# Padded sorted rows, three gating groups, six input buffers, and two shared batches ahead of the route

**Trace summary.** How to read it: one execution, slowest core, us unless ns; L and a number is a source line. 1 busy time by engine, 2 the same in 40 slices (tenths; PEclk the granted TensorE clock), 3 DMA queues, 4 the chain that set the end, 5 groups by cost and what they waited for, 6 DMA issues and landing times.

```text
span 2582.6 us, 41564 instructions
## 1 busy us (share of the span) xinstructions
PE 2382.4 (92%) x13138; PEld 2024.4 (78%) x13138; DVE 1627.7 (63%) x3756; ACT 1115.7 (43%) x2658; POOL 621.8 (24%) x520
## 2 busy tenths in 40 slices
PE   6999999999999999777989679999999999778896
PEld 5888888888888888656777458888888888656775
DVE  7555555555555555753445648888888888854446
ACT  4444444444444444422222136666666666522231
POOL 1111111111111111240211024444444444350220
PEclk9999999999999999888999789999999999898998
DMA  4424242424242424277655000000000000176655
GB/s 157 168 87 168 86 167 85 167 85 167 85 167 85 167 86 147 77 128 180 217 200 192 13 9 10 17 9 17 9 17 9 17 9 25 51 123 170 234 196 216
DMA packets 104881, 272.46 MB, mean 105 GB/s; under 512 B 8576, under 2 KB 9016, under 8 KB 100688
## 3 DMA queue, kind: packets, MB, share of 16 engines
q1 hardware_dynamic: 83056, 214.94, 23.9%
q0 software_dynamic: 11360, 37.30, 6.3%
q10 hardware_dynamic: 10368, 18.95, 2.4%
HBM read 128.69 MB, written 142.48 MB: 105 GB/s over the span
## 4 chain that ended last, share of the span: by engine, by line
PE 83%; DMA 6%; DVE 6%; POOL 2%; ACT 1%; issue 1%; SPq 1%; ACTq 0%; DVEq 0%; POOLq 0%
PE bank L73 25%; PE bank L74 24%; PE bank L75 24%; PE bank L303 5%; DMA stage_pt_hi<-sorted_x 4%; DMA sorted_x<-rows,pos 2%; PE bank L1199 2%; DVE x L1557 1%; POOL sorted_x L1585 1%; DVE stats L136 1%; DMA stage_vw_lo<-sorted_x 1%; PE bank L197 1%; DVE xT_lo L175 1%; PE bank L1213 1%; PE bank L1170 1%
## 5 line engine op out<-in xcount | busy, mean ns | idle before, releaser
L606 DVE SCALAR_TENSOR_TENSOR x<-bank,inv,x 128x512 f32<-128x512 f32 x512 | 361.9, 744 | 173.0 <-PE bank L75 170.9
L73 PE MATMUL bank<-xT_hi,w_hi 128*128 128x512 f32 x880 | 364.8, 415 | 70.1 <-DMA w_lo<-split_w 32.6
L616 DVE TENSOR_TENSOR hq_lo<-bank,hq_hi 128x512 fp32r<-128x512 f32 (+1 forms) x320 | 201.4, 637 | 279.5 <-ACT hq_hi L528 107.3
L74 PE MATMUL bank<-xT_lo,w_hi 128*128 128x512 f32 x880 | 358.9, 408 | 0.0
L75 PE MATMUL bank<-xT_hi,w_lo 128*128 128x512 f32 x880 | 353.6, 402 | 0.0
L494 ACT ACTIVATE s<-s,top 128x128 f32<-128x128 f32 (+3 forms) x512 | 282.0, 552 | 153.9 <-DVE top L598 153.9
L73 PEld LDWEIGHTS bank<-xT_hi,w_hi 128*128 128x128 f32 x880 | 171.7, 195 | 112.2 <-issue 40.6
L560 ACT ACTIVATE hq_hi<-bank 128x512 fp32r<-128x512 f32 x128 | 76.7, 599 | 387.5 <-PE bank L75 387.5
L73 PE MATMUL bank<-wo_hi,hq_hi 128*128 128x512 f32 (+1 forms) x576 | 232.4, 403 | 0.7 <-DVE xT_lo L175 0.7
L74 PE MATMUL bank<-wo_lo,hq_hi 128*128 128x512 f32 (+1 forms) x576 | 228.5, 397 | 0.0
L75 PE MATMUL bank<-wo_hi,hq_lo 128*128 128x512 f32 (+1 forms) x576 | 227.4, 395 | 0.0
(11 more groups left out here) (271 smaller groups left out, 5773.7 us busy)
## 6 DMA issues: line engine op xcount, KB each, us to landing
sorted_x<-blank SPq DMA_DIRECT2D x48, 1542.0 KB, 10.9
arena<-split_w SPq DMA_DIRECT2D x16, 2048.0 KB
split_w<-arena SPq DMA_DIRECT2D x48, 512.0 KB, 3.1
stage_pt_hi<-sorted_x ACTq DMA_DIRECT2D x48, 257.0 KB, 3.2
raw<-dram_wr SPq DMA_DIRECT2D x24, 512.0 KB, 5.8
w_raw<-dram_wa SPq DMA_DIRECT2D x16, 512.0 KB, 3.6
arrived<-routed_y SPq DMA_DIRECT2D x8, 1024.0 KB, 8.7
stage_vw_lo<-sorted_x ACTq DMA_DIRECT2D x24, 257.0 KB, 3.0
```

What stands on the lines that cost most here:

```text
L73: nc.tensor.matmul(out, hi, mov_hi, start=first, stop=False)
L74: nc.tensor.matmul(out, hi, mov_lo, start=False, stop=False)
L606: nc.vector.scalar_tensor_tensor(out=xt, in0=m.bank[6 + t % 2][:, :], scalar=m.inv[:, b, t:t + 1], in1=xt, op0=ALU.mult, op1=ALU.add).then ...
L616: return nc.vector.tensor_tensor(out, bank, hi.bitcast(F32), ALU.subtract).then_inc(done, 1)
```

**Timings so far.**

- time, median of 3 runs (range): 2593.08 us (2591.13 to 2594.33)
- the profiled execution: time, span: 2584.21 us, 2582.6 us
- TensorE matmul / weight load busy: 92% / 78%
- VectorE, ScalarE, GpSimd busy: 63%, 43%, 24%
- mean granted TensorE clock: 0.966
- chain that ended last: TensorE, DMA, VectorE, GpSimd: 83%, 6%, 6%, 2%

**Reference program.**

```python
# x: 4 x 512 x 512, 8 experts of hidden size 256, 2 chosen for each token; the shared expert has hidden size 512
xf = layernorm(x).reshape(-1, D)                      # 2048 tokens
top_logits, top_idx = jax.lax.top_k(xf @ gate_w, 2)
top_gates = jax.nn.softmax(top_logits, axis=-1)
gates = jnp.sum(one_hot(top_idx, E) * top_gates[..., None], axis=1)
h = gelu(jnp.einsum('nd,edh->neh', xf, w1) + b1)
routed = jnp.einsum('ne,ned->nd', gates, jnp.einsum('neh,ehd->ned', h, w2) + b2)
shared = gelu(xf @ shared_w1 + shared_b1) @ shared_w2 + shared_b2
x = x + routed + shared
```

**Change tried.**

- A sorted row is 528 floats (2112 bytes) instead of 514 (2056); the tail is the token's number, its choice and zeros.
- The gate works in three groups, of 8, 4 and 4 tiles, instead of two of 8.
- Sorted rows are loaded into six buffers instead of three. Both halves of the rows to be scattered lie in the arena (the first half in slot 0, the second in slot 1); slot 0 is loaded with weights after the first half is scattered, slot 1 after the second.
- The up-weights for batches B and B + 1 are loaded into `pt_hi`, `pt_lo` after attention. Batch B + 1 and all of `down(B)` now come before the route; batches B + 2 and B + 3 stay behind it.

```diff
-ROW = D + 2
-GROUPS = 2
-GT = TOKENS // GROUPS
+ROW = D + 16
+STARTS = [0, 2 * NT, 3 * NT, TOKENS]
+GROUPS = len(STARTS) - 1
+GT = 2 * NT
...
+def group(q):
+
+    return STARTS[q + 1] - STARTS[q], slice(STARTS[q], STARTS[q + 1])
...
-RING = 3
+RING = 6
+Y_RING = 3
...
     def up(v, b, j):
+        w = (m.pt_hi, m.pt_lo) if v in (B, B + 1) else m.w
         for k in range(KD):
-            if b == 0 and j == 0 and k == 0:
+            if v in (0, B + 2) and j == 0 and k == 0:
                 pe.wait_ge(f.w1_in, 32 * (SHARED * L + v // B + 1))
+            if v == B and j == 0 and k == 0:
+                pe.wait_ge(f.w1b_in, 32 * (L + 1))
...
     logits(3)
+    pe.wait_ge(f.y_added, NT * (s0 + 2))
+    rank(1)
     up(2, 2, 0)
     turn_logits(3)
     up(2, 2, 1)
     up(3, 3, 0)
-    pe.wait_ge(f.y_added, NT * (s0 + 2))
-    rank(1)
+    pe.wait_ge(g.placed, GROUPS * L + 2)
+    rank(2)
     up(3, 3, 1)
-    down(2, (0, 1, 2, 3), placed=2)
+    down(2, (0, 1, 2, 3), placed=3)
 
     up(B, 0, 0)
     up(B, 0, 1)
     down(3, (0, 1, 2, 3))
+    up(B + 1, 1, 0)
+    up(B + 1, 1, 1)
+    down(B, (0, 1, 2, 3))
     turn(0)
     turn(1)
-    down(B, (0, 1))
+    down(B + 1, (0, 1, 2, 3))
...
         if i:
             route_down(i - 1, before)
-        else:
-            down(B, (2, 3))
         turn_hidden(i)
         before = slot
-    up(B + 1, 1, 0)
-    up(B + 1, 1, 1)
-    route_down(TILES - 1, before)
-
     up(B + 2, 2, 0)
     up(B + 2, 2, 1)
-    pe.wait_ge(rt.y_out, i0 + TILES)
-    down(B + 1, (0, 1, 2, 3))
+    route_down(TILES - 1, before)
+
     up(B + 3, 3, 0)
     up(B + 3, 3, 1)
+    pe.wait_ge(rt.y_out, i0 + TILES)
     down(B + 2, (0, 1, 2, 3))
     down(B + 3, (0, 1, 2, 3))
...
     def scatter(i):
-        if i % GT == 0:
-            pool.wait_ge(g.placed, GROUPS * L + i // GT + 1)
-            pool.wait_ge(g.tagged, TAGS * L + (TAGS - 1 if i == 0 else TAGS))
+        if i in STARTS:
+            q = STARTS.index(i)
+            pool.wait_ge(g.placed, GROUPS * L + q + 1)
+            pool.wait_ge(g.tagged, GROUPS * L + q + 1)
...
     sp.wait_ge(a.av_done, B * H)
+    load_split(sp, ws, 2 * E + 2, whole, (m.pt_hi[:, 0:1024], m.pt_lo[:, 0:1024]), f.w1b_in)
     sp.wait_ge(m.bias_stored, 48)
     if L:
-        sp.wait_ge(rt.combined, 2 * TOKENS)
         sp.wait_ge(rt.w_ready, 48 * E)
+    sp.wait_ge(rt.scattered[0], 32 * GT * (L + 1))
     load_slot(0)
-    sp.wait_ge(f.up_done, KH * (s0 + B))
-    load_split(sp, ws, 2 * E + 2, whole, [t[:, 0:1024] for t in m.w], f.w1_in)
     sp.wait_ge(rt.tables_out, TABLES_OUT * (L + 1))
-    sp.wait_ge(rt.scattered, 32 * TOKENS * (L + 1))
+    sp.wait_ge(rt.scattered[1], 32 * GT * (L + 1))
     for i in range(RING):
+        if i == 2:
+            sp.wait_ge(f.up_done, KH * (s0 + B + 2))
         block = sp.value_load(m.tab[0:1, R_AT + i:R_AT + i + 1], min_val=0, max_val=BLOCKS - 1)
         load_rows(sp, m, rt, xs_d, i, block)
-    sp.wait_ge(n.turned, NT * (B * r + B))
     sp.wait_ge(rt.w_ready, 48 * (E * L + 1))
     load_slot(1)
+    load_split(sp, ws, 2 * E + 2, whole, [t[:, 0:1024] for t in m.w], f.w1_in)
```

More of the change, by code:

```diff
@@ L98, in count_constants @@
 def count_constants(nc, pool, m):
-    nc.gpsimd.memset(m.blank[:, 0:D], 0.0).then_inc(m.zeros_set, 1)
-    nc.gpsimd.memset(m.picked[:, GT, :], 0.0).then_inc(m.count_set, 1)
+    nc.gpsimd.memset(m.blank[:, :], 0.0).then_inc(m.zeros_set, 1)
+    nc.gpsimd.memset(m.picked[0][:, GT, :], 0.0).then_inc(m.count_set, 1)
+    nc.gpsimd.memset(m.picked[1][:, NT, :], 0.0).then_inc(m.count_set, 1)
+    nc.gpsimd.memset(m.meta[:, :, :], 0.0).then_inc(m.count_set, 1)
     nc.gpsimd.memset(m.need[:, :], 0.0).then_inc(m.count_set, 1)
@@ L105, in count_constants @@
     nc.gpsimd.memset(m.tri32, 0.0).then_inc(m.count_set, 1)
-    pool.wait_ge(m.count_set, 5)
+    pool.wait_ge(m.count_set, 7)
     nc.gpsimd.affine_select(out=m.tri32, in_=m.tri32, compare_op=ALU.is_ge, fill=1.0,
                             base=0, pattern=[[-1, P]], channel_multiplier=1).then_inc(m.count_set, 1)
-    pool.wait_ge(m.count_set, 6)
+    pool.wait_ge(m.count_set, 8)
     nc.gpsimd.tensor_copy(m.tri16[:, :], m.tri32).then_inc(m.count_set, 1)
-COUNT_SET = 7
+COUNT_SET = 9
 def norm_bank(m, r, b, t):
@@ L125, in normal_rows @@
     if r % 2 and b >= 2:
-        return m.rows[:, NT * (b - 2) + t, 0:D]
+        return m.rows[1][:, NT * (b - 2) + t, 0:D]
     return m.xn[:, t % 2, :]
@@ L838, in prepare @@
             pool.wait_ge(m.gw_split, 1)
+            pool.wait_ge(m.count_set, COUNT_SET)
             nc.gpsimd.tensor_tensor(m.gw[:, :, E:2 * E], m.gw_raw[:, :, :], m.gw[:, :, 0:E].bitcast(F32),
@@ L992, in wide, with across @@
     return x.rearrange("p (n a) -> p n a", a=1).to_broadcast([P, x.shape[1], n])
-def across(x, n=GT):
+def across(x, n):
     return x.rearrange("p (a e) -> p a e", a=1).to_broadcast([P, n, x.shape[1]])
+def group(q):
+    return STARTS[q + 1] - STARTS[q], slice(STARTS[q], STARTS[q + 1])
 def chained(dve, sem, count):
@@ L1005, in chained, with turned_logits @@
     return then
-def turned_logits(m, q):
-    bank, at = (7, 256) if q == 0 else (4, 0)
-    return m.bank[bank][:, at:at + GT * 2 * E]
+def turned_logits(m, b):
+    bank, at = (7, 256) if b < 2 else (4, 0)
+    at += (b % 2) * NT * 2 * E
+    return m.bank[bank][:, at:at + NT * 2 * E]
 def pick_vector(nc, dve, m, g, L, q):
@@ L1017, in pick_vector @@
     then = chained(dve, g.chain, count)
-    at = slice(q * GT, (q + 1) * GT)
+    n, at = group(q)
+    logits, pick1, pick2 = (t[:, 0:n, :] for t in (m.logits, m.pick1, m.pick2))
     def first_of_largest(top, pick, rank):
-        then(nc.vector.tensor_reduce(top, m.logits, axis=AX.X, op=ALU.max))
-        then(nc.vector.tensor_tensor(pick, m.logits, wide(top), ALU.is_equal))
-        then(nc.vector.tensor_tensor(pick, pick, across(m.table[:, RAMP]), ALU.mult))
+        then(nc.vector.tensor_reduce(top, logits, axis=AX.X, op=ALU.max))
+        then(nc.vector.tensor_tensor(pick, logits, wide(top), ALU.is_equal))
+        then(nc.vector.tensor_tensor(pick, pick, across(m.table[:, RAMP], n), ALU.mult))
@@ L1024, in first_of_largest @@
         then(nc.vector.tensor_reduce(rank, pick, axis=AX.X, op=ALU.max))
         then(nc.vector.tensor_tensor(pick, pick, wide(rank), ALU.is_equal))
[L1027 to L1030, removed]
+    dve.wait_ge(g.logits_done, B * L + STARTS[q + 1] // NT)
+    bank, first = (7, 256) if q == 0 else (4, (q - 1) * NT * 2 * E)
@@ L1031, in pick_vector @@
+    halves = m.bank[bank][:, first:first + n * 2 * E].rearrange("p (n e) -> p n e", e=2 * E)
+    then(nc.vector.tensor_copy(pick1, halves[:, :, 0:E]))
+    then(nc.vector.tensor_tensor(logits, pick1, halves[:, :, E:2 * E], ALU.add))
     assert count[0] == CHAIN * (GROUPS * L + q) + READ
-    first_of_largest(m.top1[:, at], m.pick1, m.meta[:, at, 1])
+    first_of_largest(m.top1[:, at], pick1, m.meta[:, at, 1])
     assert count[0] == CHAIN * (GROUPS * L + q) + RANKED + 1
-    then(nc.vector.scalar_tensor_tensor(out=m.logits, in0=m.pick1, scalar=-FLT_MAX,
-                                        in1=m.logits, op0=ALU.mult, op1=ALU.add))
@@ L1036, in pick_vector @@
-    first_of_largest(m.top2[:, at], m.pick2, m.rank[:, :])
-    then(nc.vector.tensor_tensor(m.picked[:, 0:GT, :], m.pick1, m.pick2, ALU.add))
+    then(nc.vector.scalar_tensor_tensor(out=logits, in0=pick1, scalar=-FLT_MAX,
+                                        in1=logits, op0=ALU.mult, op1=ALU.add))
+    first_of_largest(m.top2[:, at], pick2, m.rank[:, 0:n])
+    then(nc.vector.tensor_tensor(m.picked[q > 0][:, 0:n, :], pick1, pick2, ALU.add))
     assert count[0] == CHAIN * (GROUPS * L + q) + PICKED
@@ L1045, in place_vector @@
     dve.wait_ge(g.rank_done, GROUPS * L + q + 1)
[L1046 to L1049, removed]
+    n, at = group(q)
+    logits, place = m.logits[:, 0:n, :], m.place[:, 0:n, :]
+    base = m.base[:, q - 1, :] if q else m.table[:, REGION]
+    ranks = m.bank[7][:, 0:n * E].rearrange("p (n e) -> p n e", e=E)
+    then(nc.vector.tensor_tensor(place, ranks, across(base, n), ALU.add))
+    then(nc.vector.tensor_tensor(m.base[:, q, :], m.bank[7][:, n * E:n * E + E], base, ALU.add))
     for k, pick in enumerate((m.pick1, m.pick2)):
-        then(nc.vector.tensor_tensor(m.logits, pick, m.place, ALU.mult))
-        then(nc.vector.tensor_reduce(m.posf[:, k, :], m.logits, axis=AX.X, op=ALU.add))
+        then(nc.vector.tensor_tensor(logits, pick[:, 0:n, :], place, ALU.mult))
+        then(nc.vector.tensor_reduce(m.posf[:, k, 0:n], logits, axis=AX.X, op=ALU.add))
     assert count[0] == CHAIN * (GROUPS * L + q) + PLACED
-    nc.vector.tensor_copy(m.pos[:, :, q * GT:(q + 1) * GT], m.posf[:, :, :]).then_inc(g.placed, 1)
+    nc.vector.tensor_copy(m.pos[:, :, at], m.posf[:, :, 0:n]).then_inc(g.placed, 1)
 def gate_vector(nc, dve, m, g, L):
@@ L1083, in tables_vector @@
     total, need, incl, mask, over = m.totals[:, :], m.need[:, 4:4 + E], m.need[:, 12:12 + E], m.mask40, m.sorts
```

(132 more changed lines are left out.)

8 lines of the change are left out of this document (3 added, 5 removed).

**Outcome.** Faster: a run takes 2.3% less time than it did.

The changed kernel takes 2530.9 us (median of 4 runs, 2528.81 to 2536.63) against 2592.11 us for the kernel before (median of 4, 2591.06 to 2594.33): a ratio of 0.9766, 95% interval 0.9748 to 0.9785, or 61 us less. The profiled execution has a span of 2527.0 us, 55.6 us less than that of before.

A forecast was written before the change was run, and what follows sets the result against it. The feed-forward stages were taken as bound by TensorE's order of work, which stops for transfers: minus 70 us of waits, minus about 8 for the clock, plus about 10, so about 68 us remain: 2525 us, range 2500 to 2558.

The forecast's parts named there:

- TensorE's waits for transfers lie on the path that sets the end: In both feed-forward stages, TensorE's idling for up-weights and sorted rows, about 70 us, all lies on the path setting the end.
- longer rows let the scatter drain as it is issued: In the scatter, 2112-byte rows drain like the 2048-byte scatters (4.1 us to land against 17.7), so its issue sets the pace.
- six buffers end the loop's short waits and give the clock back: In the loop, six buffers cover a late load; short waits of about 2 us vanish and the clock no longer falls.
- the 8 us predicted for it: Term of the sum: minus about 8 us for a clock that no longer falls in the gaps.
- three groups start the scatter earlier and so help the first tile: Before the route, three groups start the scatter earlier, so the first tile is ready when the filler ends; no separate size.
- two more halves of the shared expert ahead of the route fill 11 to 13 us of the gap: Before the first sorted tile, two more halves of 48 matmuls, one up and one down, fill 11 to 13 us.
- the 10 us put down for new waits: Plus about 10 us: extra ranking makes TensorE wait for VectorE, and less shared work covers the load of routed results.

**Why the prediction was right, and where it was off.**

The prediction was 2525 us, 68 us less; measured were 2530.9 us, 61 us less. What it said of rows and buffers held; two of its steps failed, and one term of its sum was far too small.

**The main cause.** Two independent parts of the change carry the gain. The larger is the six input buffers: with three put back alone the changed kernel took 2566.9 us, which is (0.9908 - 0.9766) x 2592 = 37 us lost. The other is the row of 2112 bytes: with rows of 2056 bytes put back alone it took 2553.7 us, 25 us lost, and rows of 2112 bytes alone on the kernel before took 2564.6 us, 24 us gained. 37 and 24 make the 61, and neither depends on the other: the longer rows are worth 24 us in the kernel with three buffers and 25 us in the one with six. Of the 37 us, 29.6 lie in the two routes.

**That TensorE's waits for transfers lie on the path that sets the end: right.** TensorE had waited 38.3 us in the first stage and 34.8 in the second for up-weights and sorted rows; after the change it waits for neither. One line of the 34.8 (the kernel before, second stage):

```profile
PE bank L1199 <- DMA stage_vw_lo<-sorted_x: 2.6, 1, 2.6
```

**That longer rows let the scatter drain as it is issued: right.** The 2560 packets of a stage's scatters took 0.825 x 67 = 55 us of all DMA engines' time before and 22 us after, for 8.42 and 8.65 MB. On the kernel before, the longer rows alone also ended the wait for the second half's up-weights, which had shared the DMA engines with the scatter: from 14.9 us to none in the first stage, and from 17.6 to 1.4 in the second.

**That six buffers end the loop's short waits and give the clock back: right.** The route went from 192.7 to 173.8 us and from 187.9 to 172.5, at a granted clock of 1.00 where it had been 0.94 and 0.96. The waits for rows in the loop had been 12.7 us in each stage. Beyond them 34.3 - 25.4 = 8.9 us were saved: for as many matmuls TensorE is busy 14.4 us less in the two routes (168.5 and 168.8 us instead of 177.6 and 174.0), against 5.8 us of new waits for expert weights. Around the routes it is busy 5.3 us more for about as many matmuls, at the end of a stage at a clock of 0.81 and 0.71 where it had been 1.00 and 0.82. So 9 us remain for the clock, near the 8 us predicted for it. In the Trainium skill, "TensorE: Matmul & The Clock Gate", Part 1, a monitor sets the share of clock pulses by how busy TensorE has recently been; the trace agrees: with the waits the clock was 0.94 to 0.96, without them 1.00, for the same 1,025 matmuls.

**That three groups start the scatter earlier and so help the first tile: failed.** With two groups put back the kernel took 2528.4 us, no more than with three. The last scatter was then issued 6 us later, but the first sorted tile was turned at 1172.9 us against 1174.8 us with three groups. The step overlooked that the loads of rows also need VectorE's table of the tiles' places: with three groups that table was ready at 1167.4 us, 6 us later than with two, and 11 us after the last scatter was issued.

**That two more halves of the shared expert ahead of the route fill 11 to 13 us of the gap: failed as a gain.** They fill it: ahead of the two first tiles 47.7 us of waits are gone, TensorE is busy 22.9 us more and 13.2 us of new waits stand there, and these stretches are 11.2 us shorter. But the work came from a place that did not get shorter without it. From the route's last output to the next stage's first transpose it was 27.6 us before and 27.5 after, with 47 matmuls fewer. With the batch and its `down` put back behind the start of the route, the kernel took 2533.0 us, no clear difference. That end is a chain of its own, seen in the chain of the kernel after (start, us, what):

```profile
1348.57 0.70 DVE w_raw L1501
1349.32 0.70 issue
1350.02 3.02 DMA routed_y<-w_raw,ids
1353.12 0.37 SPq L1660
1353.53 7.47 DMA arrived<-routed_y
1361.03 0.76 DVE x L1585
...
1366.95 0.70 DVE x L1471
1367.79 0.77 PE bank L74
```

The last tile is scattered, the routed results are loaded, VectorE combines batch 0 and adds batch B + 2, and only then may the last `down` start. Less work beside this chain means only that TensorE idles in it, 8.5 us in each stage. Part of that idle time may come from VectorE's own order: it stands still for 5.1 us until the routed results arrive, and the four additions of batch B + 2 (2.5 us), for which the last `down` waits, come behind the combining in its program. The other order was not tried. With the shared batches and the two groups both put back the kernel took 2528.7 us, no longer than with them.

**The term that was mis-sized** is the 10 us put down for new waits. The trace has 16.3 us in the first stage (8.5 before the last `down`, 2.9 for expert weights in the loop, 4.9 at ranking and logits) and 19.7 in the second (8.5, 2.9, 6.6 and 1.7): 36 us. With 73 us of waits gone, 9 for the clock and 9.4 us that came outside these stages, 73 + 9 + 9.4 - 36 = 55.4, beside the 55.6 us between the two profiled spans. So the two errors, 26 us of waits too few and 9.4 us outside the stages that no step foresaw, partly offset each other: that far, the nearness of the forecast is luck.

**What to carry to other kernels.**

Before you move work to fill a gap, look at what the place it comes from would do without it: where a chain of transfers sets that place's length, the moved work only moves the idle time. Where many small waits stand in a loop, read how long the slowest load takes and not the median (here 9.9 us against 3.2), look what was issued just before it, and give the ring of buffers that lead; the clock that comes back is part of the gain. When the DMA engines are saturated at a low rate, compare what a byte costs in engine time with another scatter of the same kernel: the row's length may be what costs. And before you hurry one transfer, list all that its reader waits for.

**What the runs showed of the hardware.**

- 56 bytes more in a row made the scatter 2.5 times cheaper: 2560 packets took 55 us of all DMA engines' time at 2056 bytes and 22 us at 2112. It was so in two kernels each (55 and 54 us against 22 and 22). The rows' places in SBUF are not it, as they stayed 2112 bytes apart when only the rows in HBM went back to 2056. Whether the row's start or its length does it was not tried. In the Trainium skill, "DMA: Bandwidth & Descriptors", How a descriptor splits into AXI transactions, a transaction that reads must start on a 256-byte boundary, so that a descriptor which starts off one also pays for the bytes below its start. Were a row's write charged like that, either row would cost at most 72 beats of 32 bytes, an estimate from that page; the two rows differ in the traces by a factor of 2.5.
- The first logits came at 1083.5 to 1086.5 us in the changed kernel and the five made from it, and at 1091.3 and 1089.1 us in the kernel before and the one made from that. The time is gained ahead of the feed-forward stage, in attention, whose order the change doesn't touch: from 100 to 1000 us TensorE is busy throughout at a clock of 1.00 in both traces, and the records show 5271 matmuls instead of 5235. Rows of 2056 bytes in HBM did not undo it. The places of buffers in SBUF differ between the two families; whether that is the reason was not tried.
- A load of 257 KB of sorted rows took 7.6 to 9.9 us when it was issued 1.0 to 2.0 us after a load of 2 MB of expert weights, six times out of six in the first stage of the kernel before; the median of all 32 loads there was 3.2 us.
